# Differential attention of 8 heads: another order of TensorE's blocks in an item, and ScalarE copies the gathered rows out of PSUM

**Profiler page.** The page is one execution under the profiler, slowest core; times in us unless marked ns, Lnnn a source line. Parts: engine busy times, 40 slices in busy tenths (PEclk is TensorE's granted clock), DMA queues, the critical chain, the costliest instruction groups (busy, mean ns, idle before and its releaser), DMA issues. The chain is left out here.

```text
span 1665.7 us, 29522 instructions
## 1 busy us (share of the span) xinstructions
PE 1410.4 (85%) x9181; PEld 823.3 (49%) x9239; DVE 1198.1 (72%) x2827; ACT 1115.0 (67%) x2522; POOL 460.4 (28%) x610
## 2 busy tenths in 40 slices
PE   4797677999999786894799999998598978999979
PEld 4355574777777685893122222223497452222345
DVE  6477535878778755536999999995744668999466
ACT  3454566889899675554499898986564444988833
POOL 1131433433433253571220202020464001221100
PEclk8698697999999888897699999999699897999979
DMA  2002213311300143113230304002212115222000
GB/s 84 5 1 102 80 52 105 77 42 36 77 1 1 55 129 117 51 52 108 54 89 1 89 2 109 1 1 102 53 47 84 51 49 129 71 64 52 1 1 26
DMA packets 75077, 93.81 MB, mean 56 GB/s; under 512 B 11200, under 2 KB 61504, under 8 KB 74544
## 3 DMA queue, kind: packets, MB, share of 16 engines
q1 hardware_dynamic: 67088, 77.27, 16.5%
q0 software_dynamic: 6144, 12.60, 2.6%
q10 hardware_dynamic: 1696, 2.10, 0.6%
HBM read 57.22 MB, written 34.70 MB: 55 GB/s over the span
## 5 line engine op out<-in xcount | busy, mean ns | idle before, releaser
L2386 DVE TENSOR_REDUCE MAXI<-psum 128x1 f32<-128x512 f32 x768 | 473.0, 683 | 36.9 <-PE psum L2107 32.8
L2275 ACT ACTIVATE BIG<-psum 128x512 f32<-128x512 f32 x768 | 410.8, 607 | 61.3 <-PE psum L2128 54.7
L2107 PE MATMUL psum<-KM,QS 64*128 64x512 bf16 x768 | 256.8, 404 | 41.2 <-DVE MAXI L2386 25.0
L2128 PE MATMUL psum<-QM,KM 64*128 64x512 bf16 x768 | 235.4, 389 | 2.2 <-DVE REST L2376 1.9
L2138 PE MATMUL psum<-BIG,VST 128*32 128x512 f32 x1536 | 204.6, 604 | 4.9 <-ACT OT L2289 4.2
L2973 DVE TENSOR_TENSOR LOWS<-EX,HIGHS 128x1024 fp32r<-128x1024 f32 x128 | 158.3, 1240 | 60.1 <-POOL HIGHS L3029 31.9
L2107 PEld LDWEIGHTS psum<-KM,QS 64*128 64x128 bf16 x768 | 56.9, 94 | 223.3 <-DVE MAXI L2386 194.5
L2915 ACT ACTIVATE EX<-psum 128x512 f32<-128x512 f32 x256 | 154.0, 609 | 17.3 <-PE psum L2830 16.6
L3029 POOL CAST HIGHS<-EX 128x512 fp32r<-128x512 f32 x128 | 109.0, 852 | 177.9 <-ACT EX L2915 114.1
L1214 PE MATMUL psum<-m_XT,m_W 128*128 128x128 f32 x992 | 139.8, 287 | 3.0 <-DVE m_XT L1479 2.6
L1214 PEld LDWEIGHTS psum<-m_XT,m_W 128*128 128x128 f32 x992 | 128.2, 202 | 7.3 <-DVE m_XT L1479 3.2
(11 more groups left out here) (363 smaller groups left out, 2477.1 us busy)
## 6 DMA issues: line engine op xcount, KB each, us to landing
BIG<-in_w_dram SPq DMA_DIRECT2D x24, 512.0 KB
parts<-PART SPq DMA_DIRECT2D x24, 384.0 KB, 2.6
parts<-PART SPq DMA_DIRECT2D x24, 256.0 KB, 2.3
rows<-N SPq DMA_DIRECT2D x16, 256.0 KB, 2.9
N<-y SPq DMA_DIRECT2D x16, 256.0 KB, 4.1
QS<-parts SPq DMA_DIRECT2D x32, 128.0 KB, 3.9
QS<-parts SPq DMA_DIRECT2D x14, 256.0 KB, 5.5
parts<-PART SPq DMA_DIRECT2D x24, 128.0 KB, 1.8
```

Of the source, the lines that this page charges most:

```text
L2107: last = pe.matmul(peaks_at(PK * n + i)[:, k, :], QS[r, buf, g, qt * P:(qt + 1) * P], KM[r, buf, g, m, :], start=True, stop=True)
L2128: pe.matmul(bank_of(("score", n, i)), KM[r, buf, g, m, kt * P:(kt + 1) * P], QM[r, n % 2, MAPS[at] // slots, :], start=True, stop=True).th ...
L2275: act.activation(EX[n % 2][:, kt, MAPS[j], :], bank_of(("score", n, i)), ACT.Exp, scale=SM_SCALE).then_inc(S["exp"].sem, 1)
L2386: dve.tensor_reduce(MAXI[:, n % 2, qt, columns], peaks_at(PK * n + i), AX, ALU.max, negate=True).then_inc(S["reduced"].sem, 1)
```

**Old kernel.**

| | before |
|---|---|
| median of 3 runs | 1671.63 us (1665.5 to 1673.55) |
| the profiled execution: its time, its span | 1667.57 us, 1665.7 us |
| busy in the whole span: PE, DVE, ACT, POOL | 1410.4, 1198.1, 1115.0, 460.4 us |
| stretch 1500 to 1550 us (inside the layer): PE, DVE, ACT, POOL | 46.56, 47.06, 44.06, 8.21 us of 50 |
| granted clock in that stretch | 1.00 |

**Task.**

```python
# b, s, e = 4, 512, 128; H = 8 heads, DH = 16, F = 8
qs = (x @ Wq.T).reshape(b, s, H, 2, F)
ks_ = (x @ Wk.T).reshape(b, s, H, 2, F)
vs = (x @ Wv.T).reshape(b, s, H, DH)
scores = jnp.einsum('bqhif,bkhif->ibhqk', qs, ks_) * F ** (-0.5)
atts = jax.nn.softmax(scores, axis=-1)
att = atts[0] - diff_weight * atts[1]
o = jnp.einsum('bhqk,bkhe->bqhe', att, vs)
rms = jax.lax.rsqrt(jnp.mean(o * o, axis=(-2, -1), keepdims=True) + eps)
out = ((o * rms * norm_w).reshape(b, s, e) @ Wo.T + bo) * (1.0 - diff_weight)
```

**Patch.** Three tables of positions differ for kind 3: the peaks are issued ahead of other scores, the second and third `value` come one score earlier, and the `gather` one score earlier. The copy `keep` of 128 by 272 values runs on ScalarE, after the exponential at `AT_GATHER + 1`; the copies of the last two items stay on VectorE at the end of the layer. Kind 2 keeps its order and its engine.

```diff
-        AHEAD_OF = {2: (...), 3: (0, 1, 2, 3, 3, 4, 6, 6, 7, 8, 10, 10, 12, 12, 14, 14)}[kind]
+        AHEAD_OF = {2: (...), 3: (0, 1, 2, 3, 4, 5, 6, 6, 8, 8, 10, 10, 11, 13, 13, 15)}[kind]
         AT_PLACE = {2: (9,), 3: (10, 12)}[kind]
-        AT_VALUE = {2: (4, 7, 11, 14), 3: (4, 8, 10, 14)}[kind]
+        AT_VALUE = {2: (4, 7, 11, 14), 3: (4, 7, 9, 14)}[kind]
...
-        AT_GATHER = {2: 3, 3: 6}[kind]
+        AT_GATHER = {2: 3, 3: 5}[kind]
         AT_KEEP = 4
         AT_PROJECT = (3, 7)
-        ACT_KEEPS = kind == 2
         AT_KEEP_ACT = AT_GATHER + 1
...
             eng.wait_ge(S["gathered"].sem, S["gathered"].at(u + 1))
-            if ACT_KEEPS and b >= 2 and g == 0:
+            if u == groups - 2:
+                eng.wait_ge(S["kept"].sem, S["kept"].at(u))
+            if b >= 2 and g == 0:
                 eng.wait_ge(S["post"].sem, S["post"].at(6 * (b - 2) + 3))
...
-                if ACT_KEEPS:
+                if kind == 3 and u >= groups - 2:
+                    last = eng.tensor_copy(rows_out, rows_in)
+                else:
                     last = eng.activation(rows_out, rows_in, ACT.Copy)
-                else:
-                    last = eng.tensor_copy(rows_out, rows_in)
...
-                        if ACT_KEEPS and i == AT_KEEP_ACT and ended(n - 2) is not None:
+                        if i == AT_KEEP_ACT and ended(n - 2) is not None:
                             keep(act, ended(n - 2))
...
-                if ACT_KEEPS:
+                if kind == 2:
                     keep(act, ended(items - 1))
...
-                        if not ACT_KEEPS and i == AT_KEEP and ended(n - 2) is not None:
-                            keep(dve, ended(n - 2))
...
-                if not ACT_KEEPS:
+                if kind == 3:
                     keep(dve, ended(items - 1))
```

More of the change, by code:

```diff
@@ L1945, in diff_attention @@
         LEAD = 24 // PW
-        AHEAD_OF = {2: (0, 0, 1, 2, 3, 4, 5, 5, 7, 8, 9, 11, 11, 12, 13, 14), 3: (0, 1, 2, 3, 3, 4, 6, 6, 7, 8, 10, 10, 12, 12, 14, 14)}[kind]
+        AHEAD_OF = {2: (0, 0, 1, 2, 3, 4, 5, 5, 7, 8, 9, 11, 11, 12, 13, 14), 3: (0, 1, 2, 3, 4, 5, 6, 6, 8, 8, 10, 10, 11, 13, 13, 15)}[kind]
         AT_PLACE = {2: (9,), 3: (10, 12)}[kind]
-        AT_VALUE = {2: (4, 7, 11, 14), 3: (4, 8, 10, 14)}[kind]
+        AT_VALUE = {2: (4, 7, 11, 14), 3: (4, 7, 9, 14)}[kind]
         AT_VALUE_LAST = (1, 3, 5, 6)
```

**Predicted.** It took VectorE to bound the layer most, ScalarE close behind. Copies off VectorE 6 us plus shorter waits for peaks 2 us made 8 us: 1671.6 - 8 = 1663.6 us, predicted as 1663.5, 8 times in 10 between 1655 and 1671.

**Effect.** Run time went up by 0.84%.

| | before | after |
|---|---|---|
| median | 1671.35 us (10 runs, 1665.5 to 1675.12) | 1683.82 us (10 runs, 1679.69 to 1691.82) |
| span of the profiled execution | 1665.7 us | 1682.4 us |
| busy DVE, ACT, PE in the span | 1198.1, 1115.0, 1410.4 us | 1195.7, 1119.6, 1431.4 us |
| 13 items, from the third to the last start of `negate` | 148.39 us | 159.23 us |

The ratio of after to before is 1.0084, with a 95% interval of 1.0063 to 1.0105: the kernel became slower by 12.5 us. One execution of the kernel before, beside the later experiments, took 3303.96 us and is counted as slow; the ratios leave it out.

A forecast was written before the change was run, and what follows sets the result against it.

The forecast's parts named there:

- spreads the peaks more evenly: Peaks among the scores in the new order: shorter VectorE waits, a fifth of 10.8 us over 13 items, 2 us a layer.
- 14 copies of 0.43 us taken off the busiest engine: Copies of gathered rows, 14 of 16 a layer, moved from VectorE to ScalarE: 14 x 0.43 = 6.0 us saved.
- ScalarE has room: Copies on ScalarE between exponentials: about 0.4 us each, 5.6 us in all against 16.5 us idle before its exponentials.
- The way to a slower kernel that the prediction named: Copy between ScalarE's exponentials delays freeing a ring bank 0.4 us; 0.6 us lost an item, 1681 us; over 0.5% slower, 0.06.
- Its other half: Earlier value and gather meet unfinished exponentials; TensorE waits in order, later peaks come late; within the same 0.6 us an item.

**Why the prediction was wrong.**

It forecast 1663.5 us, faster, between 1655 and 1671 us, and the kernel took 1683.82 us, slower than before by a ratio of 1.0084 (1.0063 to 1.0105). It had added up 6 us for copies taken off VectorE and 2 us for an evener order of peaks, and had put nothing down for TensorE, which was busy for 46.56 of 50 us beside VectorE's 47.06.

**The main cause** is the new order of TensorE's blocks, not the copy. With the order alone 13 items of the layer took 162.87 us in place of 148.39, with the copy on ScalarE alone 148.36, with both 159.23. About half of the whole change's loss in these items is that peaks and scores, which use 64 rows each, now stand beside a neighbour on the same half of the rows: a score follows the peak that waited for VectorE by 0.22 to 0.23 us, where before they started together. With the peaks put on the other halves at the same places in the list the 13 items take 154.09 us, 5.1 of 10.8 us less; and the same edit in the kernel before, which breaks its pairs, costs 12.9 us with nothing else changed. In the whole execution the first of these edits shows less, a median of 1681.28 us for 1683.82; the second shows its whole size, 1684.52 us for 1672.26.

**The step that failed first: that the new order "spreads the peaks more evenly" and brings 2 us back.** Made alone, it brought a loss of 14.5 us over 13 items. The table of the peaks was read as a spacing for VectorE. It is also a choice of who is whose neighbour in TensorE's list. The trace before showed it: peak and score both at 1544.64 us, each 0.39 us long. VectorE's idle time before its maxima went from 10.8 us to 23.4 us in 13 items, not down.

**The second step that failed: that 14 copies of 0.43 us taken off the busiest engine are worth 6.0 us.** Alone they were worth nothing, 11.08 us an item for 11.07 and 0.9999 of the whole time (0.9976 to 1.0023). VectorE was busiest by the average, but the copy stood in a stretch where VectorE waits for TensorE, 0.71 us an item at 1540.67 us; rid of the copy it waited 0.17 and 0.79 us. It also costs VectorE 0.35 us of its pace, as the start of the next maximum shows (1537.14 to 1537.49), and not its 0.43 us of length. Only within the new order did the move pay, 162.87 - 159.23 = 3.6 us, since VectorE there waits in small pieces all through the item and the copy lies on the chain.

**Right: that ScalarE has room.** The copy took 391 ns for an estimate of 0.4 us, and with the old order it delayed nothing.

**The way to a slower kernel that the prediction named** had the size, 0.6 us an item for a measured 0.71, but not the cause, so the size is luck: it put the loss first on the copy between ScalarE's exponentials, and without the new order there is none. Its other half was that an earlier value and gather meet exponentials that aren't done. The places of values and gather alone do cost 0.68 us an item. But the values' weight loads then wait for ScalarE for only 4.2 us between 1421 and 1565 us, less than the 9.4 us before (and 10.0 us in which the profile names nothing that they waited for, in place of 1.4); with the whole change it is 14.4 us. So waiting for exponentials is not shown to be the reason.

**The rest of the loss.** Of the 5.7 us that stay with the peaks on the other halves, 2.5 us are what four intervals with projections lose beyond 0.28 us each. There TensorE's matmuls wait for VectorE's copy out of the projection's bank for 1.7 us, as they do with the whole change; before there is no such wait in this stretch, and it comes with the new peaks and not with the new values. Whether it makes all of the 2.5 us is not shown. The 0.28 us an undisturbed item is not settled either. It is no lost pairing, as peaks and scores have 17 different starts in both kernels. The new order stops the run of peaks and scores for a block of 128 rows seven times an item and not six, since the third value no longer stands right behind a place. A value starts 0.31 us behind the last pair (1545.24 to 1545.55 us before), where a next pair would start 0.22 us behind; by that I estimate 0.1 us for the seventh stop.

Outside the 13 items the profiled spans differ by 5.9 us more (16.7 in all). Among them, the item just ahead of the 13 took 14.64 us after and 10.50 before. Windows of the two traces (busy PE, PEld, DVE, ACT, POOL, granted clock, DMA share, GB/s), before:

```profile
1395.00:1400.00 5.00, 4.98 (x13) 1.28 (x12) 3.55 (x7) 3.21 (x7) 0.00 (x0) 0.56 0.20 68
1400.00:1405.00 5.00, 3.95 (x26) 1.24 (x24) 4.92 (x9) 4.93 (x11) 2.99 (x5) 1.00 0.51 170
```

and after:

```profile
1405.00:1410.00 5.00, 4.32 (x17) 1.14 (x17) 3.64 (x6) 3.89 (x8) 1.84 (x2) 0.50 0.46 155
1410.00:1415.00 5.00, 5.00 (x21) 1.41 (x19) 3.76 (x8) 4.36 (x10) 0.00 (x0) 0.74 0.54 145
```

TensorE's granted clock was 0.50 (1.2 GHz) until about 1412 us after, and until about 1399 us before; in either trace the matmuls were busy for 4.98 us or more of the 5 us in which it rose. With the new order alone it was 1.00 (2.4 GHz) all through this item, which took 11.85 us. So about 1.35 of the 4.1 us come with the order, and I estimate that the other 2.8 us go with the later rise of the clock. Why it rose later, and whether that belongs to the change, is not shown by one trace of each kernel.

**What to carry to other kernels.**

Before blocks are moved in the list of TensorE, write down which rows each one uses. Where the shapes say `64*128` and two lines start at the same time, the order holds a pairing, and a move by one place can cost a step of 0.23 us each time; look first at the blocks that wait for another engine, since ready blocks of the other half can start ahead of their place. Count the pairs, but try the order: the count of steps gave the direction in each of the runs here and the size in few. Work taken off the engine with the highest busy share paid here only where no longer wait took its place: look at what that engine does just after it, and if it is a wait, expect the wait to grow. And an engine's list with a fixed place for a rare task, like the copy out of a projection, hangs on the pace of what is counted before it.

**What the runs showed of the hardware.**

Two matmuls of 64 rows and 512 columns in bf16 on different halves of the rows start within 0.01 us of each other; on the same half they start 0.22 to 0.23 us apart at the full granted clock, though the profile gives each a length of 0.38 to 0.39 us. Matmuls on different halves do not always start in the order of the list: at 1559.07 us after, a peak on rows 0 to 63 started together with a peak on rows 64 to 127, and 0.22 us before a score on rows 64 to 127 that stands between them in the list. The halves matter for the whole time too: the choice of halves alone, in a kernel with the same blocks in the same places, moved the whole execution by a ratio of 1.0092 (1.0055 to 1.0129). TensorE's busy time doesn't tell it: its share was 85% of the span both before and after.
